# Accumulating y by DMA in a selective-scan kernel, and three of four half-states read out on GpSimd

### What does this kernel compute?

```python
def step(h, inps):                              # state h: (sequences, 512 channels, 16 states)
    dt_t, B_t, C_t, u_t = inps
    dA = jnp.exp(dt_t[..., None] * A)
    h = h * dA + dt_t[..., None] * B_t[:, None, :] * u_t[..., None]
    y = jnp.einsum('bds,bs->bd', h, C_t)        # sum over the 16 states
    return (h, y)
...
y = ys.transpose(1, 0, 2) + u * D_param
y = y * jax.nn.silu(z)
return y @ W_out.T
```

### Which lines change?

Every addition to y becomes a DMA issued by GpSimd that adds the half-state to y in SBUF (512 KB each, 1024 of them). Ahead of each stands a small GpSimd instruction on one column (`mark`). GpSimd multiplies both halves of the even states and the second half of the odd states by C; VectorE keeps the first half of the odd states. ScalarE now copies C of every state into one of two SBUF buffers. A new addition to a half of y waits until the one before it to that half has landed, and the scan waits for the landing of the addition that read its buffer. The gating of y with z (`gated`) is placed ahead of the addition of the slot's other group.

```diff
-        c_s = sb("c_s", [P, G])
+        c_s = [sb(f"c_s{i}", [P, G]) for i in range(2)]
...
+        def products(s):
+            return 3 * (s // 2) + 2 + s % 2
...
             def broadcast_c(k, par, s):
-                if s % 2 == 1:
-                    pe.wait_ge(c_copied, DS // 2 * k + (s + 1) // 2)
-                elif not (first(k, 1) and s == 0):
-                    pe.wait_ge(hc_done, DS * k + s)
+                if not (first(k, 1) and s == 0):
+                    pe.wait_ge(c_copied, DS * k + s)
+                    if s % 2 == 0:
+                        pe.wait_ge(hc_done, DS // 2 * k + s // 2)
...
                 def copy_c(s):
                     act.wait_ge(c_ready, DS * k + s + 1)
-                    if not (first(k, 1) and s == 0):
-                        act.wait_ge(hp_done, DS * k + s)
-                    act.copy(c_s[:, :], c_ps[:, :]).then_inc(c_copied, 1)
+                    if not (first(k, 1) and s < 2):
+                        act.wait_ge(hp_done, 3 * DS // 2 * k + products(s - 2))
+                    act.copy(c_s[s % 2][:, :], c_ps[:, :]).then_inc(c_copied, 1)
...
-                    if scan and s % 2 == 0:
+                    if scan:
                         copy_c(s)
...
                     if not (first(k, 1) and s < 2):
-                        dve.wait_ge(y_added, 2 * i - 3 + half)
+                        dve.wait_ge(y_moved[half], 16 * (i - 1))
...
-                def read_out(g, s, half):
-                    i = DS * g + s
-                    hh = hbuf[s % 2][:, two(half), :]
-                    if half == 0:
-                        dve.wait_ge(c_ready, i + 1)
-                    dve.wait_ge(scan_done, 2 * i + 1 + half)
-                    dve.tensor_tensor(hh, hh, spread(c_ps, two(half)), ALU.mult).then_inc(hc_done, 1)
+                def read_out(s):
+                    i = DS * k + s
+                    hh = hbuf[s % 2][:, two(0), :]
+                    dve.wait_ge(c_copied, i + 1)
+                    dve.wait_ge(scan_done, 2 * i + 1)
+                    dve.tensor_tensor(hh, hh, spread(c_ps, two(0)), ALU.mult).then_inc(hc_done, 1)
...
-                    if s > 0 and s % 2 == 0 and scan:
-                        read_out(k, s - 1, 1)
-                    elif s == 0 and mix:
-                        read_out(f, DS - 1, 1)
...
                         if s % 2 == 1:
-                            read_out(k, s, 0)
+                            read_out(s)
...
-                    if s % 2 == 0:
-                        if half == 0:
-                            pool.wait_ge(c_copied, DS // 2 * g + s // 2 + 1)
+                    if s % 2 == 0 or half == 1:
+                        pool.wait_ge(c_copied, i + 1)
                         pool.wait_ge(scan_done, 2 * i + 1 + half)
-                        c = c_s[:, :].unsqueeze(1).to_broadcast([P, 2, G])
+                        c = c_s[s % 2][:, :].unsqueeze(1).to_broadcast([P, 2, G])
                         pool.tensor_tensor(h, h, c, ALU.mult).then_inc(hp_done, 1)
-                        pool.wait_ge(hp_done, i + 1 + half)
+                        pool.wait_ge(hp_done, 3 * DS // 2 * g + products(s) - (half == 0))
                     else:
-                        pool.wait_ge(hc_done, i + half)
+                        pool.wait_ge(hc_done, DS // 2 * g + s // 2 + 1)
                     if s == 0 and half == 0:
                         pool.wait_ge(skip_ready, g + 1)
                     if s > 0:
-                        pool.wait_ge(y_added, 2 * i - 1 + half)
-                    pool.tensor_tensor(y, y, h, ALU.add).then_inc(y_added, 1)
+                        pool.wait_ge(y_moved[half], 16 * i)
+                    pool.tensor_tensor(mark[:, half:half + 1], consts[:, 0, 0:1], consts[:, 0, 0:1], ALU.add)
+                    pool.dma_start(y, h, accum_op=ALU.add).then_inc(y_moved[half], 16)
...
                     if mix and s == 0:
                         gather(f, yacc[1 - par], DS - 1, 1)
+                    if mix and s in (0, 1):
+                        y, z = yacc[1 - par][:, two(half), :], zs[:, two(half), :]
+                        pool.wait_ge(y_moved[half], 16 * DS * (f + 1))
+                        pool.wait_ge(zs_ready, DC * f + 2 * half + 2)
+                        pool.tensor_tensor(y, y, z, ALU.mult).then_inc(gated, 1)
                     if scan and s > 0:
                         gather(k, yacc[par], s - 1, 1)
-                    if mix and s in (0, 1):
-                        y, z = yacc[1 - par][:, two(half), :], zs[:, two(half), :]
-                        pool.wait_ge(y_added, 2 * DS * (f + 1))
-                        pool.wait_ge(zs_ready, DC * f + 2 * half + 2)
-                        pool.tensor_tensor(y, y, z, ALU.mult).then_inc(gated, 1)
```

More of the change, by code:

```diff
@@ L106, in build @@
         lg = sb("lg", [P, GN, NE])
+        mark = sb("mark", [P, 2])
         sm = sb("sm", [P, 3, GN])
@@ L123, in build @@
         set_dve, set_act, set_pool = map(sem, ["set_dve", "set_act", "set_pool"])
-        b_ready, c_ready, exp_done, dbu_done, scan_done, hc_done, y_added = map(
-            sem, ["b_ready", "c_ready", "exp_done", "dbu_done", "scan_done", "hc_done", "y_added"])
+        b_ready, c_ready, exp_done, dbu_done, scan_done, hc_done = map(
+            sem, ["b_ready", "c_ready", "exp_done", "dbu_done", "scan_done", "hc_done"])
         c_copied, hp_done = map(sem, ["c_copied", "hp_done"])
+        y_moved = [sem(f"y_moved{i}") for i in range(2)]
         ln_summed = [sem(f"ln_summed{i}") for i in range(3)]
```

### Where does the old version spend its time?

One profiled execution on the slowest core, in us unless ns is written; L12 is line 12 of the kernel. 1 busy time (PEld: TensorE's weight loads), 2 busy tenths in 40 slices (PEclk: granted clock), 3 DMA queues, 4 the chain that ended last, 5 costly groups with the idle time before them and its releaser, 6 DMA issues.

```text
span 5407.6 us, 52096 instructions
## 1 busy us (share of the span) xinstructions
PE 4335.9 (80%) x13696; PEld 2519.0 (47%) x13696; DVE 4976.4 (92%) x3754; ACT 3672.7 (68%) x6658; POOL 4545.4 (84%) x2232
## 2 busy tenths in 40 slices
PE   3358888888888788888888888788888888888789
PEld 1124444444444444544444444444444454445455
DVE  4999999999999999999999999999999999999961
ACT  4566766777666777676777676777676677676653
POOL 3888888988888998888998888898888998888960
PEclk6579999999999999999999999999999999999999
DMA  2000000000000000000000000000000000000000
GB/s 80 4 8 0 12 12 13 12 13 4 8 13 12 13 12 8 5 12 13 12 13 8 4 13 12 13 12 8 5 12 13 12 13 8 4 12 8 8 8 8
DMA packets 31160, 62.88 MB, mean 12 GB/s; under 512 B 5152, under 2 KB 5424, under 8 KB 30320
## 3 DMA queue, kind: packets, MB, share of 16 engines
q1 hardware_dynamic: 30832, 59.09, 3.3%
HBM read 42.31 MB, written 16.78 MB: 11 GB/s over the span
## 4 chain that ended last, share of the span: by engine, by line
POOL 24%; DVE 24%; issue 24%; PE 16%; ACT 11%; DVEq 1%; POOLq 0%; SPq 0%; ACTq 0%; DMA 0%
POOL yacc L861 12%; DVE hbuf L722 11%; POOL hbuf L853 10%; DVE dbu_ps L712 7%; PE f_ps L259 6%; DVE dtu L697 3%; ACT da L474 3%; PE r_ps L312 3%; PE r_ps L301 2%; PE f_ps L293 2%; ACT dtu L602 1%; DVE dtu L768 1%; PE b_ps L246 1%; ACT h L514 1%; ACT o_n L506 1%
## 5 line engine op out<-in xcount | busy, mean ns | idle before, releaser
L861 POOL TENSOR_TENSOR yacc<-yacc,hbuf 128x1024 f32<-128x1024 f32 x1024 | 2531.8, 2479 | 401.4 <-DVE hbuf L731 345.4
L722 DVE TENSOR_TENSOR_SCAN hbuf<-da,dbu_ps 128x1024 f32<-128x1024 f32 x1024 | 2338.0, 2283 | 59.4 <-ACT da L474 3.7
L474 ACT ACTIVATE da<-dt,a_neg 128x508 f32<-128x508 f32 x2048 | 1348.2, 710 | 16.3 <-issue 9.8
L853 POOL TENSOR_TENSOR hbuf<-hbuf,c_s 128x1024 f32<-128x1024 f32 x512 | 1211.5, 2366 | 149.5 <-ACT c_s L565 149.5
L712 DVE TENSOR_TENSOR dbu_ps<-dtu,b_ps 128x1024 f32<-128x1024 f32 x1024 | 1251.9, 1223 | 89.8 <-PE b_ps L246 69.0
L514 ACT ACTIVATE h<-f_ps,bn 128x512 f32<-128x512 f32 x1024 | 789.6, 771 | 722.4 <-PE f_ps L259 722.0
L293 PE MATMUL f_ps<-wo_s,h 128*128 128x256 f32 x4096 | 1057.6, 387 | 0.9 <-ACT h L514 0.9
L259 PE MATMUL f_ps<-h,w_s 128*128 128x512 f32 x2048 | 1038.6, 633 | 0.0
L259 PE MATMUL f_ps<-t_t,w_s 128*128 128x512 f32 x2048 | 955.7, 598 | 0.0
L293 PEld LDWEIGHTS f_ps<-wo_s,h 128*128 128x128 f32 x4096 | 752.7, 194 | 165.3 <-issue 71.8
L312 PE MATMUL r_ps<-x_t,w_in_s 128*128 128x512 f32 x1024 | 563.0, 677 | 188.6 <-DVE dtu L697 174.4
(11 more groups left out here) (90 smaller groups left out, 4275.6 us busy)
## 6 DMA issues: line engine op xcount, KB each, us to landing
x_in<-in_x SPq DMA_DIRECT2D x32, 512.0 KB, 3.4
t_acc<-in_x SPq DMA_DIRECT2D x32, 512.0 KB, 3.5
out_y<-t_acc SPq DMA_DIRECT2D x32, 512.0 KB, 2.7
w_s<-in_w SPq DMA_DIRECT2D x2, 2048.0 KB, 10.0
wo_s<-in_wo SPq DMA_DIRECT2D x1, 2048.0 KB, 16.6
w_in_s<-in_w_in SPq DMA_DIRECT2D x1, 1024.0 KB
w_out_s<-in_w_out SPq DMA_DIRECT2D x1, 512.0 KB
row<-in_rows SPq DMA_DIRECT2D x1, 260.0 KB
```

Of the source, the lines that this page charges most:

```text
L474: ins = act.activation(by_time(da[s % 2][:, d, :], 1), by_time(dt[par][:, d, :], 1), ACT.Exp, scale=a_neg[:, d, s:s + 1])
L722: dve.tensor_tensor_scan(hf, df, dbu_ps[:, :, :].rearrange("p c t -> p (c t)"), 0.0, ALU.mult, ALU.add).then_inc(scan_done, 1)
L853: pool.tensor_tensor(h, h, c, ALU.mult).then_inc(hp_done, 1)
L861: pool.tensor_tensor(y, y, h, ALU.add).then_inc(y_added, 1)
```

### How fast was the old version?

| | before |
|---|---|
| time, median of 3 runs | 5409.7 us |
| the profiled execution's own time | 5409.4 us |
| its span | 5407.6 us |
| VectorE busy | 4976.4 us (92%) |
| GpSimd busy | 4545.4 us (84%) |
| TensorE busy | 4335.9 us (80%) |
| ScalarE busy | 3672.7 us (68%) |
| DMA, mean | 12 GB/s |

### What happened to the run time?

Slower: a run takes 1.5% more time than it did.

The changed kernel takes 5491.19 us (median of 4 runs, 5486.78 to 5495.1) where the kernel before, beside it, takes 5410.74 us: 1.0146 times as long, 95% interval 1.0128 to 1.0163. It is slower by 80 us.

What follows compares the result with a forecast made beforehand. VectorE, busy 163.32 of 170 us, was taken to bound the steady part; of the 311 us of products removed from it, 230 us were taken as gained after possible waits and SBUF traffic, giving 5180 us, range 5100 to 5450 us.

Steps and rivals of the forecast that it cites:

- VectorE sets the pace: In the steady part VectorE bounds the time, busy 163.32 of 170 us, against GpSimd's 150.54 and TensorE's 145.58.
- VectorE sheds 311 us of products: On VectorE, half of its 512 products with C go, 256 of 1215 ns, or 311 us.
- the DMAs fit: In the DMA queue, two additions per state take 6.4 us of a period near 10, landing before the buffer's reuse.
- each mark and issue on GpSimd: On GpSimd, even 1.5 us each would make 8.1 us per state, below the 9.6 or so that VectorE needs.
- the price of the new wait: At VectorE's remaining product with C, waiting for ScalarE's copy may cost 0.6 us and more, 256 times.
- room: On ScalarE, 256 added copies of 0.58 us, 148 us, were said to find room.
- The rival told for the slower side: Accumulating DMAs at 5.6 us, or issues holding GpSimd 2.5 us and more; DMA case about 5900 us; slower overall 0.22.
- the worth of the 311 us of products: In the whole kernel's time, 230 us of VectorE's 311 us of removed products were taken as gained.

### Why was the prediction wrong?

The forecast was 5180 us, 230 us faster; measured were 5491.19 us, 80 us slower. The main cause is a wait that the change put into VectorE's own order of work: its remaining product with C now starts only when ScalarE has copied that C to SBUF. VectorE stood idle 385.8 us ahead of 256 such products, where it had stood idle 45.2 us ahead of 512. With the order of the two readers of C turned round, ScalarE's copy placed later to suit, and everything else kept, the kernel took 5264.19 us; with that product fed from other data, so that it waits for nobody, 5308.01 us. The wait put into the kernel before, with ScalarE's added copies and no DMA additions, cost 166 us (5578.33 us).

- That VectorE sets the pace was right only in part. It was the busiest, 163.32 of 170 us, and a wait in its order did cost time. But in the kernel before GpSimd has 24% of the chain of work that ended last, as much as VectorE. Making the additions by DMA instead of on GpSimd, with VectorE keeping all of its products, took 27 us off VectorE and made the kernel 77 us faster.
- That VectorE sheds 311 us of products was right in size (621.9 to 311.9 us); its busy time fell by 272 us.
- That the DMAs fit was right. The sum allowed 3.2 us of the DMA engines and 5 to 6 us to landing per addition; measured were 2.67 and 4.4 us. Up to 1.5 us were allowed for each mark and issue on GpSimd; measured were 0.25 and 0.91 us. What the forecast missed is that they are a gain: the kernel before with the DMA additions, and the gating of y moved as the change has it, took 5335.38 us.
- The step that failed is the price of the new wait. The forecast named it: the product "now waits for ScalarE's copy instead of the matmul, which may cost 0.6 us and more of 256 times". That is the length of the copy, 154 us in all, and the sum kept only 80 us back for it and all other losses. Measured were 385.7 us over 256, or 1.51 us each. The copy takes 0.57 us, but it stands in ScalarE's fixed queue behind exponentials, an activation of the experts and at times a table load, and began 1.77 us after C was in PSUM in the mean of 195 of them. The forecast gave ScalarE "room" for the copies, and pointed at one copy's line, which shows only its length. ScalarE was busy 68% of the span; room in the mean says nothing about when its turn comes.
- The rival told for the slower side, 5.6 us per accumulating DMA or an issue of 2.5 us, was the wrong one: neither appeared.
- A second term was mis-sized as well, the worth of the 311 us of products. The best kernel with the whole change, at 5264.19 us, is 84 us above the forecast, although it has the 77 us that nobody forecast. From the kernel before with only the DMA additions (5335.38 us) to the kernel with the readers' order turned round (5264.19 us) lie the 256 products that VectorE gave up, and 71 us came of it. In the profiles VectorE's busy time falls there by 219 us, with a small operation on 128x16 elements having grown by 47 us (5.6 to 52.7 us in total), while its idle time rises by 142: ahead of the read-outs (45.3 to 93.4 us, for C from TensorE), of `drive` (48.1 to 79.0), of the scans (63.8 to 91.3) and of the convolution (27.0 to 49.7), and the rest in smaller ones. So the 311 us brought 71, where the forecast counted on 230. No one engine takes over; TensorE, ScalarE and VectorE hand work round in a fixed order, and waits grow in several places at once. ScalarE's added copies, with the waits for them, account for 44 us in the kernel without the wait (5308.01 to 5264.26 us without them). What the rest hangs on was not isolated.
- The granted clock of TensorE doesn't explain the loss: it was 0.926 in the mean of the profiled execution before and 0.929 after. It was 0.942 with the readers' order turned round and 0.940 without wait and added copies, with TensorE busy 4286.5 and 4279.5 us against 4323.4 us in the changed kernel. So some of these two kernels' gain, of the 44 us too, may come by the clock; that was not separated.

Put together from the kernel with the DMA additions alone: VectorE's busy time less 244.5 us, its wait for the copy more 340.5 us, its other idle time more 58 us; this makes the 154 us, rounded, between the profiled spans of 5339.5 and 5493.2 us.

### What carries over to other kernels?

When a reader on the engine that sets the pace is made to wait for another engine's work, price the wait by when that engine's turn comes in its queue, not by how long its instruction takes or how busy it is in the mean. Where two engines must take turns at one buffer, try letting the one that sets the pace go first: here this order, with the copy moved behind, was worth 227 us of 5491. Work taken off the busiest engine may come back only in part (here 71 of 311 us), and each half of such a change deserves its own run: the additions by DMA, which looked like the risk, came with a gain of 77 us, and the new split of the products, which looked like the gain, brought the wait that lost it.

### What did the runs show of the hardware?

An operation of VectorE with both inputs in SBUF and one of GpSimd hold each other up. In the kernel before, by the timeline (start, duration, instruction) around one VectorE operation on two SBUF tiles (L740):

```profile
3077.54 6.71 POOL L861 TENSOR_TENSOR yacc<-yacc,hbuf 128x1024 f32<-128x1024 f32 x2
...
3078.00 4.04 DVE L740 SCALAR_TENSOR_TENSOR yacc<-zs,yacc 128x2048 f32<-128x2048 f32 x1
```

In the kernel before with the additions to y made by DMA GpSimd is idle there, and the same operation takes 2.28 us:

```profile
3040.68 2.28 DVE L742 SCALAR_TENSOR_TENSOR yacc<-zs,yacc 128x2048 f32<-128x2048 f32 x1
...
3043.64 0.19 POOL L835 TENSOR_TENSOR ln_tmp<-ln_var,consts 128x4 f32<-128x4 f32 x1 [4.25 <-ACT t_t L487]
```

Two additions of GpSimd took 6.71 us together where one alone takes 2.36 us (the median). The Trainium skill, "SBUF — State Buffer", section "SBUF: two separate sides", says that a GpSimd operation that reads SBUF and a VectorE operation with two SBUF inputs share a pair of ports that the one which starts first holds for its whole instruction, the other waiting. By that rule the later one waits out the earlier one's rest, and the trace agrees: 4.04 us are 2.28 us and 1.76 us of waiting, and GpSimd's first addition had 1.90 us to go (begun at 3077.54, 2.36 us long) when VectorE's instruction began, 0.14 us more than the wait.

The wait is in the busy time, not the idle time, and hits tiny instructions hardest. VectorE's subtraction on 128x16 elements, as the source view of that same kernel with the DMA additions has it (duration ns min/median/max):

```profile
L754 DVE TENSOR_TENSOR lg<-lg,sm x32: 175/3036/3129, 358.3 to 5241.5; 128x16 f32<-128x16 f32 x32
```

It takes 0.18 us undisturbed and 2.6 us or more in 29 of the 32 groups; in the kernel before it was 0.99 us in the median. One of the long ones:

```profile
3227.26 0.88 POOL L864 DMA_DIRECT2D yacc<-hbuf  x1 [0.24 <-issue]
...
3227.54 3.04 DVE L754 TENSOR_TENSOR lg<-lg,sm 128x16 f32<-128x16 f32 x1
...
3227.86 2.67 POOL L855 TENSOR_TENSOR hbuf<-hbuf,c_s 128x1024 f32<-128x1024 f32 x1
```

It ends with GpSimd's product, though by the records it began 0.32 us before that product and 0.28 us after the DMA issue. In a group where it began 0.02 us before an issue (3069.39 against 3069.41) it took 0.17 us. So the issue seems to hold it up as well, and the product after it; no run tested this by itself.

GpSimd's products lengthened from 2366 to 2504 ns in the mean once the DMAs ran beside them (2530 ns with the DMA additions alone). In the latter kernel that is an overlap in the records. Of the 300 products that its timeline gives singly from 1000 to 4000 us, 174 begin before GpSimd's instruction ahead of them has ended, by 0.30 us in the mean, and take 2.67 us in the median; the other 126 take 2.36 us in the median, and none over 2.46 us. Less the overlap both are about 2.37 us, so the work itself was not slower.
